# Residual x added in the up stage, four staging buffers in front, and group magnitudes summed by column quarters

## The chip, the cores and the metric

The kernel runs on the 8 cores of one Trainium2 chip. Each core works on 1024 of the 8192 token rows and on all weights; the cores exchange nothing. The metric is the device time of the slowest core in microseconds. TensorE multiplies matrices, VectorE and ScalarE do element-wise work, GpSimd and SyncE here only issue DMA transfers.

## The reference, cut to what matters

One transformer layer in two parts, each on a layer-normed x and each added to x. In the first part all four weights but the up weight go through ternary rounding with one scale for the whole matrix; in the second part the scale is one per group of 64 weights.

```python
def _weight_quant(w):                     # qkv_w, o_w, ffn_down_w
    scale = 1.0 / jnp.maximum(jnp.mean(jnp.abs(w)), 1e-05)
    return jnp.clip(jnp.round(w * scale), -1, 1) / scale
# first part, on n = layernorm(x), 16 heads of 128, blocks of 256 tokens
h = rmsnorm(n, attn_norm_w);  q, k, v = bitlinear(h, qkv_w)   # rope on q and k
x1 = n + bitlinear(softmax(q k / sqrt(128), causal) v, o_w)
gate, val = split(rmsnorm(x1, ffn_norm_w) @ ffn_up_w.T)
x = x + x1 + bitlinear(silu(gate) * val, ffn_down_w)
# second part, on layernorm(x) = z
def ternary_quant(w, g=64):
    w_g = w.astype(bfloat16).reshape(-1, g)
    scale = jnp.clip(jnp.mean(jnp.abs(w_g), axis=-1, keepdims=True), 1e-08, None)
    return jnp.clip(jnp.round(w_g / scale), -1, 1) * scale
gate, up = split(z @ ternary_quant(w_gate_up).T)
x = x + rms_norm(silu(gate) * up) @ ternary_quant(w_proj).T
```

## The kernel before

The program is written engine by engine; every order is written out by hand, and semaphores tie the engines. SBUF is one arena whose regions are reused from stage to stage. Weights come in units of 1 MB (128 partitions x 2048 float32).

Stage 1, until about 195 us: all 48 QKV units are read once for the mean magnitude. SyncE and ScalarE issue the loads into an eight-buffer ring (`mring`), ScalarE sums magnitudes (L795), VectorE and TensorE make the layer norm and its transposes. The norm weight `anw` is read as a full 128 x 2048 tile, and the rope tables (`cosS`, `sinS`) are read in the middle of the loop.

Stage 2, to about 700 us: 96 slots on TensorE, a slot being 16 matmuls of 512 columns. In each group of 24 slots, 8 make V tiles (L557) and 16 make Q and K tiles (L581). Attention (scores L470 to L476, transposes, values) is pushed in between the slots (`at_start`, `at_middle`). A QKV unit n is read again into `fst`, a ring of two buffers, and is rounded at slot `u_slot(n)`: scaled (ScalarE L814, or VectorE for V units), then turned into signs (L823). The same two buffers also take the 16 units of wo twice: once for their mean (`om_slot`, VectorE L994, all in slots 0 to 16), once for rounding (`or_slot`). The order of these loads is the list `seq`; load j waits until the user of load j - 2 is done.

Stage 3, slots 96 to 127: the output projection (L598). For each of eight token tiles SyncE loads x again, ScalarE normalizes it (L853), VectorE adds the projection; SyncE stores the result (y1) in HBM. Stage 4 is the up projection (L622), 64 units in 128 halves, with SiLU on ScalarE (L896) and products and maxima on VectorE; in its gaps ScalarE reads the 32 down units for their mean through two buffers (`dn_mean`).

Stage 5 is the down projection in four column blocks w of 512 (L659, the last one L687). VectorE first scales and rounds the 32 activation tiles (the `dn_rnd` loop), and TensorE follows it in block 0. GpSimd's queue brings, for each token tile tc and block w, x and then y1 on top of it (an accumulating transfer) into `x2_row`, in the order tc, w; `dn_evac(w, tc)` (L1303) adds the PSUM tile to it. The first eviction of a block waits for all eight tiles of that block.

Stages 6 and 7 are gate-up (128 units) and projection (64 units). ScalarE makes the magnitudes (`abs_of`, L923) and the signs (`sign_of`, L928) of a unit. TensorE sums magnitudes over a group with a block matrix of ones: the group runs over 4 (gate-up) or 8 (projection) partitions and over the k tiles of the unit, so `group_sum` (L676) is 16 matmuls of 128 columns or 8 of 256 into one bank. VectorE (`finish`) turns the sums into scales and builds the rounded unit in five dependent steps. Then TensorE multiplies: `gu_half` (L711), two halves of 16 matmuls of 512 columns, or the 64 matmuls of L748. The sums of unit u + 1 are made right before the matmuls of unit u. SiLU, squares (`square_of`) and their accumulation (`acc_of`) run beside.

## Time and profile before

| | |
|---|---|
| time, median of 3 runs | 3087.42 us (3086.56 to 3090.73) |
| the profiled execution, its own time | 3087.49 us |
| span of its slowest core (core 1) | 3085.9 us; all cores 3075.3 to 3085.9 |
| TensorE matmul busy | 2765.0 us, 90% |
| VectorE / ScalarE busy | 55% / 50% |
| DMA | 501 MB, mean 162 GB/s |

A busy share alone says little here, since the stages have different limits. What counts in each stage is which engine waits and for what; the chain that ended last and the waits of TensorE tell this.

### The profile page before, as it was taken

How to read it: one execution, taken by the hardware profiler on the slowest of the kernel's cores; microseconds unless marked ns; L12 is line 12 of the kernel's file. 1: busy time of each engine (PE TensorE's matmuls, PEld its weight loads, DVE VectorE, ACT ScalarE, POOL GpSimd, SP SyncE). 2: the span in 40 equal slices, each digit the busy share in tenths (PEclk: the TensorE clock that was granted, in tenths of full speed). 3: DMA queues.
4: the chain of work that ended last, by engine and by line, in shares of the span. 5: the costliest groups of instructions: out<-in, count | busy, mean ns of one | idle time of the engine just before them, and what ended most of it. 6: DMA issues, size and time to landing. Idle time of an engine off the chain costs nothing.

```text
span 3085.9 us, 45794 instructions; the slowest of 8 cores (3075.3 to 3085.9 us)
## 1 busy us (share of the span) xinstructions
PE 2765.0 (90%) x17190; PEld 1557.2 (50%) x17190; DVE 1700.3 (55%) x2343; ACT 1554.9 (50%) x1447; POOL 134.8 (4%) x205
## 2 busy tenths in 40 slices
PE   0048999998999999739999999999999999999999
PEld 0023444444444444314445555555555557888888
DVE  3556565665422222622456666666666666565565
ACT  4773667743222221535446666666666665444443
POOL 0000000000000000140000000000000000010000
PEclk9989999999999999879999999999999999999999
DMA  9976445415477766694433333333333334455552
GB/s 309 340 247 223 151 152 196 158 51 155 111 173 170 175 157 137 170 267 141 164 137 137 137 133 132 134 136 137 137 137 137 136 134 150 156 183 172 164 164 97
DMA packets 97129, 501.23 MB, mean 162 GB/s; under 512 B 10256, under 2 KB 26768, under 8 KB 47504
## 3 DMA queue, kind: packets, MB, share of 16 engines
q1 hardware_dynamic: 69632, 396.58, 37.3%
q0 software_dynamic: 23824, 76.56, 11.5%
q10 hardware_dynamic: 3456, 25.17, 2.4%
q8 instruction: 140, 2.29, 0.3%
q14 instruction: 77, 0.63, 0.1%
HBM read 506.66 MB, written 25.17 MB: 172 GB/s over the span
## 4 chain that ended last, share of the span: by engine, by line
PE 77%; DMA 12%; ACT 4%; DVE 3%; issue 3%; POOL 0%; SPq 0%; ACTq 0%; DVEq 0%; POOLq 0%
PE pall L711 29%; PE pall L622 14%; PE pall L748 14%; DMA arena<-wqkv_u 6%; PE pall L676 6%; PE pall L659 4%; DMA arena<-x 3%; PE pall L598 3%; PE pall L557 2%; DMA arena<-wo_u 2%; PE pall L687 1%; PE pall L581 1%; DVE arena L994 1%; ACT arena L823 1%; ACT arena L814 1%
## 5 line engine op out<-in xcount | busy, mean ns | idle before, releaser
L711 PE MATMUL pall<-arena 128*128 128x512 bf16 x4096 | 907.2, 380 | 0.2 <-issue 0.2
L988 DVE TENSOR_TENSOR arena<-arena 128x2048 bf16<-128x2048 bf16 (+3 forms) x736 | 828.4, 1133 | 77.8 <-DVE arena L988 33.5
L923 ACT ACTIVATE arena<-arena 128x2048 bf16<-128x2048 f32 x192 | 366.7, 1910 | 568.3 <-DVE arena L988 566.6
L711 PEld LDWEIGHTS pall<-arena 128*128 128x128 bf16 x4096 | 395.9, 98 | 454.8 <-issue 3.1
L748 PE MATMUL pall<-arena 128*128 128x256 bf16 x4096 | 459.1, 273 | 0.0
L622 PE MATMUL pall<-arena 128*128 128x512 bf16 x2048 | 444.4, 380 | 0.7 <-DVE arena L1061 0.7
L748 PEld LDWEIGHTS pall<-arena 128*128 128x128 bf16 x4096 | 401.6, 98 | 47.2
L928 ACT ACTIVATE arena<-arena 128x2048 bf16<-128x2048 f32 x192 | 366.5, 1909 | 48.5 <-PE pall L711 39.1
L988 DVE TENSOR_TENSOR arena<-arena,pall 128x512 f32<-128x512 f32 (+1 forms) x322 | 203.9, 682 | 323.3 <-PE pall L622 320.5
L622 PEld LDWEIGHTS pall<-arena 128*128 128x128 bf16 x2048 | 200.7, 98 | 242.9 <-issue 3.1
L985 DVE TENSOR_SCALAR arena<-pall 128x128 bf16<-128x128 f32 (+2 forms) x195 | 64.9, 333 | 419.5 <-PE pall L676 417.3
L581 PE MATMUL pall<-arena 128*128 128x512 bf16 x1024 | 238.0, 387 | 7.9 <-DVE arena L984 6.0
L659 PE MATMUL pall<-arena 128*128 128x512 bf16 x768 | 169.9, 384 | 58.7 <-DVE arena L1303 46.4
L439 PE MATMUL pall<-arena 128*128 128x128 bf16 x576 | 50.9, 241 | 190.5 <-DVE arena L984 180.4
L896 ACT ACTIVATE arena<-pall 128x512 f32<-128x512 f32 x64 | 38.2, 597 | 339.4 <-PE pall L622 339.4
L676 PE MATMUL pall<-arena 128*128 128x128 bf16 (+1 forms) x2560 | 201.6, 230 | 3.0 <-ACT arena L923 2.0
L676 PEld LDWEIGHTS pall<-arena 128*128 128x128 bf16 x2560 | 174.9, 98 | 39.2 <-issue 3.7
L985 DVE TENSOR_SCALAR arena<-arena 128x1 f32<-128x1 f32 (+4 forms) x145 | 89.2, 620 | 151.7 <-ACT arena L779 65.6
L581 PEld LDWEIGHTS pall<-arena 128*128 128x128 fp8e4 x1024 | 99.3, 99 | 121.3 <-issue 17.5
L659 PEld LDWEIGHTS pall<-arena 128*128 128x128 bf16 x768 | 75.4, 99 | 154.3 <-issue 67.0
L439 PEld LDWEIGHTS pall<-arena 128*128 128x128 bf16 x576 | 42.9, 109 | 209.8 <-issue 199.5
L557 PE MATMUL pall<-arena 128*128 128x512 fp8e4 x512 | 125.0, 398 | 22.8 <-DVE arena L988 10.9
(107 smaller groups left out, 2014.5 us busy)
## 6 DMA issues: line engine op xcount, KB each, us to landing
arena<-wgu_u SPq DMA_DIRECT2D x128, 1024.0 KB, 4.9
arena<-wqkv_u SPq DMA_DIRECT2D x64, 1024.0 KB, 5.9
arena<-wdn_u SPq DMA_DIRECT2D x64, 1024.0 KB, 6.7
arena<-wpr_u SPq DMA_DIRECT2D x64, 1024.0 KB, 5.0
arena<-wo_u SPq DMA_DIRECT2D x32, 1024.0 KB, 5.7
arena<-wup_u POOLq DMA_DIRECT2D x64, 512.0 KB, 6.9
arena<-wqkv_u ACTq DMA_DIRECT2D x24, 1024.0 KB, 11.9
arena<-x SPq DMA_DIRECT2D x16, 1024.0 KB, 8.8
```

The costliest lines, as they stand in the source:

```text
L439: i = e.transpose(dst[:, j * 128:(j + 1) * 128], src[:, j * 128:(j + 1) * 128], identb)
L557: mm = e.matmul(pm[ti][:], actT[:, k, tc, :], tern[(12 * G + kq) % 8][:, kk * 512:(kk + 1) * 512], start=k == 0, stop=k == KD - 1)
L581: mm = e.matmul(pm[s % 4][:], kc(tern[n % 8])[:, k, :], actT[:, k, th * 4:th * 4 + 4, :].rearrange("p t c -> p (t c)"), start=k == 0, stop ...
L622: mm = e.matmul(pm[up_bank(u, th)][:], kc(upr[u % 4])[:, k, :], actT[:, k, th * 4:th * 4 + 4, :].rearrange("p t c -> p (t c)"), start=k == ...
L659: mm = e.matmul(pm[tc][:], svq_t(k)[:, tc * 128:(tc + 1) * 128], dnq[qd][:, kk * 512:(kk + 1) * 512], start=k == 0, stop=k == DN_K - 1)
L676: mm = e.matmul(pm[b][:, 0:cw(u)], quad if u < NGU else octm, kcu(u, wab[u % 2])[:, k, :], start=k == 0, stop=k == kw(u) - 1)
L711: mm = e.matmul(pm[o % 5][:], kc(wqg[u % 3])[:, k, :], svq_t(k)[:, th * 512:(th + 1) * 512], start=k == 0, stop=k == KD - 1)
L748: mm = e.matmul(pm[tc // 2][:, (tc % 2) * 256:(tc % 2 + 1) * 256], h2_t(8 * ch + kk)[:, tc * 128:(tc + 1) * 128], kcu(u, wqg[u % 3])[:, kk ...
L923: e.activation(out=wab[u % 2], in_=stg[n % 2], func=AF.Abs).then_inc(S("tw_abs"), 1)
L928: e.activation(out=wqg[u % 3], in_=stg[u % 2], func=AF.Sign).then_inc(S("tw_sgn"), 1)
L985: return e.tensor_scalar(out=out, in0=in0, scalar1=s1, scalar2=s2, op0=op0, op1=op1)
L988: return e.tensor_tensor(out=out, in0=a, in1=b, op=op)
```

## The change

Group sums: the sums are made in two steps. `part_sum` multiplies with a 128 x 32 matrix of ones blocks (every fourth column of the old one) and gives each quarter of the unit's columns its own 32 PSUM partitions; half of the k tiles lie side by side in 256 columns, and two rounds add up. VectorE (`fold`) reduces the 8 or 4 k tiles to one column each, scales by 1/64 and spreads the result, with a mask, to a bf16 tile; one matmul (`join_sum`) brings it to all partitions. ScalarE makes SiLU before the signs, and squares one half at a time into one bank.

Residual: SyncE loads x during the up stage, VectorE adds it to the rows in SBUF, and the sum (x2) is stored in place of y1. In the down stage there is one load per piece, in the order w, tc. The down units' means use one buffer.

Front: the staging ring has four buffers until slot 44, three until 68, then two. The wo means go to slots 5 to 35, and the wo rounding to slots 40 to 80. The two passes of ScalarE's rounding lie one slot apart. The first two V slots of a group do two tiles over two k steps each. `anw` comes as one row that TensorE spreads; the rope tables come after the loop.

```diff
 def u_slot(n):
-        return 82 + n - 44 if n >= 44 else 2 * n - 6
+        return 81 + n - 44 if n >= 44 else 2 * n - 7
 def or_slot(k):
-        return 19 + 4 * k
+        return 40 + 8 * k // 3
 def om_slot(i):
-        return i * 10 // 12 if i < 12 else (11, 13, 15, 16)[i - 12]
+        return 5 + 2 * i
...
+    STG, used, count = {}, {}, {}
+    for j, (slot, kind, i) in enumerate(seq):
+        free = 4 if slot < 44 else 3 if slot < 68 else 2
+        k = min(range(free), key=lambda q: used.get(q, -1))
+        STG[kind, i] = (k, count.get(k, 0), seq[used[k]][1:] if k in used else None)
+        used[k] = j
+        count[k] = count.get(k, 0) + 1
...
 # SyncE, up stage
+            e.dma_start(out=stg[0], in_=wdn_u[n]).then_inc(S("dm_ld"), 16)
+            if 1 <= n <= NTC:
+                if n > 1:
+                    e.wait_ge(S("x2_add"), n - 1)
+                    x2_store(e, n - 2)
+                e.dma_start(out=stg[1], in_=x_in[(n - 1) * 128:n * 128, :]).then_inc(S("xa_ld"), 16)
 # GpSimd, down stage
-        for j in range(32):
-            tc, w = j // 4, j % 4
-            e.wait_ge(S("dn_rnd"), j + 1)
-            e.dma_start(out=x2_row(tc)[:, w, :], in_=x_in[...]).then_inc(S("xp_ld%d" % (j % 4)), 16)
-            if j >= 2:
-                residual_add(e, j - 2)
+        for w in range(4):
+            if w:
+                e.wait_ge(S("dn_t"), 64 * (w - 1) + 8)
+            for tc in range(NTC):
+                e.wait_ge(S("dn_rnd"), 4 * tc + w + 1)
+                e.dma_start(out=x2_row(tc)[:, w, :], in_=x2_hbm[...]).then_inc(S("x2r_ld%d" % w), 16)
...
 # TensorE, V slots
+            if kind == "v" and th == 0 and j < 2:
+                for kq in range(2):
+                    e.wait_ge(S("rnd"), rnd_n["u", 12 * a + kq])
+                    if kq:
+                        at_middle(s)
+                    for ti in (2 * j, 2 * j + 1):
+                        v_tile(s - j, a, th, kq, ti)
...
-        def group_sum(u):
-            e.wait_ge(S("tw_abs"), u + 1)
-            b = 5 if u < NGU or u % 2 == 0 else 4
-            for k in range(kw(u)):
-                mm = e.matmul(pm[b][:, 0:cw(u)], quad if u < NGU else octm, kcu(u, wab[u % 2])[:, k, :],
-                              start=k == 0, stop=k == kw(u) - 1)
-            mm.then_inc(S("gs_mm"), 1)
+        def part_sum(u):
+            e.wait_ge(S("tw_abs"), u + 1)
+            if u:
+                e.wait_ge(S("gs_fd"), u)
+            block32 = (quad if u < NGU else octm).rearrange("p (g r) -> p g r", r=4)[:, :, 0]
+            nk, nc4 = kw(u) // 2, cw(u) // 4
+            for i in range(2):
+                for j in range(4):
+                    mm = e.matmul(pm[5][32 * j:32 * j + 32, 0:256].rearrange("p (k c) -> p k c", k=nk), block32,
+                                  kcu(u, wab[u % 2])[:, nk * i:nk * i + nk, nc4 * j:nc4 * j + nc4], start=i == 0, stop=i == 1)
+            mm.then_inc(S("gs_pt"), 1)
+        def join_sum(u):
+            e.wait_ge(S("gs_cp"), u + 1)
+            if u:
+                e.wait_ge(S("tern"), u)
+            e.matmul(pm[6 if u < 3 else 7][:, 0:cw(u)], join, spread[:, 0:cw(u)], start=True, stop=True).then_inc(
+                S("gs_mm"), 1)
...
         for u in range(2, NGU):
             e.wait_ge(S("tern"), u + 1)
-            group_sum(u + 1)
+            join_sum(u + 1)
             gu_half(u, 0)
+            part_sum(u + 2)
             gu_half(u, 1)
...
 # ScalarE
             abs_of(n)
-            sign_of(n)
             if u % 2:
                 silu_of((u - 1) // 2)
+            sign_of(n)
-            if v == 4:
+            if v == 6:
                 e.wait_ge(S("r3s"), 1)
...
 # VectorE, up stage
+            if 2 <= m2 < 2 + NTC:
+                t = m2 - 2
+                e.wait_ge(S("xa_ld"), 16 * (t + 1))
+                tt(ctx_row(t), ctx_row(t), stg[1].rearrange("p (g c) -> p g c", g=8), ALU.add).then_inc(S("x2_add"), 1)
 # VectorE, group sums
+        def fold(u):
+            c = cw(u) // 4
+            e.wait_ge(S("gs_pt"), u + 1)
+            red(folded[:, 0:c], pm[5][:, 0:256].rearrange("p (k c) -> p c k", c=c), ALU.add).then_inc(S("gs_fd"), 1)
+            e.wait_ge(S("gs_fd"), u + 1)
+            stt(spread[:, 0:cw(u)].rearrange("p (q c) -> p q c", q=4), folded[:, 0:c].unsqueeze(1).broadcast_to([128, 4, c]),
+                1.0 / 64.0, (qmg if u < NGU else qmp).rearrange("p (q c) -> p q c", q=4), ALU.mult, ALU.mult).then_inc(
+                    S("gs_cp"), 1)
 # VectorE, down block 3
-            if tc == 3:
+            if tc == 2:
+                fold(0)
+            if tc == 4:
                 finish(0)
-            if tc == 6:
+                fold(1)
+            if tc == 7:
                 finish(1)
```

## Rows read from the trace of the kernel before

**Rows 1.** The page, its head: the slowest core, and busy time by engine.

```profile
span 3085.9 us, 45794 instructions; the slowest of 8 cores (3075.3 to 3085.9 us)
...
PE 2765.0 (90%) x17190; PEld 1557.2 (50%) x17190; DVE 1700.3 (55%) x2343; ACT 1554.9 (50%) x1447; POOL 134.8 (4%) x205
```

**Rows 2.** The page, the chain that ended last, by line, as shares of the span.

```profile
PE pall L711 29%; PE pall L622 14%; PE pall L748 14%; DMA arena<-wqkv_u 6%; PE pall L676 6%; PE pall L659 4%; DMA arena<-x 3%; PE pall L598 3%; PE pall L557 2%; DMA arena<-wo_u 2%; PE pall L687 1%; PE pall L581 1%; DVE arena L994 1%; ACT arena L823 1%; ACT arena L814 1%
```

**Rows 3.** The chain in order of time: start us, us, what. Gate-up, then projection.

```profile
2104.52 6.91 PE pall L711 x32
2112.32 6.91 PE pall L711 x32
...
2799.27 6.99 PE pall L748 x64
2807.13 6.99 PE pall L748 x64
```

**Rows 4.** Busy us (instructions) of PE, PEld, DVE, ACT, POOL; PEclk; DMA share; GB/s.

```profile
2080.00:2140.00 60.00, 60.00 (x375) 31.11 (x373) 40.12 (x53) 36.67 (x32) 0.00 (x0) 1.00 0.38 134
```

**Rows 5.** Groups by line and shape: busy us, mean ns | idle before, releaser.

```profile
L994 DVE TENSOR_REDUCE arena<-pall 128x2 f32<-128x256 f32 x32 | 13.5, 422 | 66.1 <-PE pall L476 66.1
...
L985 DVE TENSOR_SCALAR arena<-pall 128x128 bf16<-128x128 f32 x128 | 37.4, 292 | 245.5 <-PE pall L676 245.5
...
L985 DVE TENSOR_SCALAR arena<-pall 128x256 bf16<-128x256 f32 x64 | 27.1, 424 | 171.8 <-PE pall L676 171.8
...
L988 DVE TENSOR_TENSOR arena<-arena 128x1024 f32<-128x1024 f32 x34 | 41.6, 1225 | 3.3
...
L711 PEld LDWEIGHTS pall<-arena 128*128 128x128 bf16 x4096 | 395.9, 98 | 454.8 <-issue 3.1
```

**Rows 6.** Timeline of TensorE in the score matmuls: start us, us, what.

```profile
275.34 0.39 PE L470 MATMUL pall<-arena 64*128 64x256 bf16 x2
275.67 0.23 PE L472 MATMUL pall<-arena 128*128 128x128 bf16 x1
275.83 0.28 PE L474 MATMUL pall<-arena 64*128 64x128 bf16 x2
```

**Rows 7.** Timeline of TensorE in the QKV stage, with [idle before, releaser].

```profile
223.04 15.73 PE L557 MATMUL pall<-arena 128*128 128x512 fp8e4 x64 [7.69 <-DVE arena L984]
...
287.38 0.56 PE L534 MATMUL pall<-arena 128*128 128x1 f32 x2 [6.79 <-DVE arena L994]
...
331.67 5.41 PE L557 MATMUL pall<-arena 128*128 128x512 fp8e4 x16 [4.03 <-DVE arena L988]
```

**Rows 8.** Waits of TensorE, whole span: us in total, times, longest us.

```profile
PE pall L659 <- DVE arena L1303: 46.4, 1, 46.4
...
PE pall L557 <- DVE arena L988: 10.9, 4, 4.0
PE pall L439 <- ACT arena L836: 8.0, 5, 2.3
```

**Rows 9.** Timeline and chain in the down stage: block 0, rounding, block 1.

```profile
1327.43 13.97 PE L659 MATMUL pall<-arena 128*128 128x512 bf16 x64 [0.67 <-DVE arena L985]
...
1328.53 0.69 DVE L985 TENSOR_SCALAR arena<-arena 128x1024 bf16<-128x1024 f32 x1
...
1387.77 112.04 PE pall L659 x512
```

**Rows 10.** DMA issues by line: KB each, median us from issue to landing.

```profile
arena<-x POOLq DMA_DIRECT2D x32, 256.0 KB, 9.1
```

**Rows 11.** Busy us by stretch of stage 1, columns as in rows 4.

```profile
100.00:120.00 20.00, 1.86 (x16) 1.62 (x16) 10.26 (x15) 12.59 (x16) 0.00 (x0) 1.00 1.00 344
```

**Rows 12.** Timeline of TensorE in the output projection.

```profile
765.48 1.01 PE L439 MATMUL pall<-arena 128*128 128x128 bf16 x8 [9.24 <-DVE arena L984]
```

**Rows 13.** Timeline of TensorE before the first gate-up unit and early in the projection.

```profile
1569.82 1.01 PE L668 MATMUL pall<-arena 128*128 128x128 bf16 x8 [5.23 <-DVE arena L1319]
...
2607.93 1.03 PE L676 MATMUL pall<-arena 128*128 128x256 bf16 x8 [1.98 <-ACT arena L923]
```

More of the change, by code:

```diff
@@ L306, in cw @@
         return 128 if n < NGU else 256
+    join, qmg = V(2592, 128, 128, BF16), V(2848, 128, 128, BF16)
+    qmp = stats[:, 256:384].bitcast(BF16)
+    spread, folded = PV(197.25, 128, 256, BF16), V(3648, 128, 64, F32)
     def kcu(n, ap):
@@ L440, in turn @@
             i.then_inc(sem, 1)
-        e.wait_ge(S("const_ld"), 96)
         e.wait_ge(S("ones"), 6)
+        e.wait_ge(S("anw_ld"), 16)
+        for w in range(4):
+            e.matmul(pm[w][:], ones128[0:1, :], anw_row[:, w * 512:(w + 1) * 512], start=True, stop=True).then_inc(
+                S("anw_bc"), 1)
+        e.wait_ge(S("const_ld"), 80)
         for t in range(NTC):
@@ L696, in tensor @@
             if tc == 2:
-                group_sum(0)
-            if tc == 5:
-                e.wait_ge(S("tern"), 1)
-                group_sum(1)
+                part_sum(0)
+            if tc == 3:
+                join_sum(0)
+            if tc == 4:
+                part_sum(1)
+            if tc == 6:
+                join_sum(1)
         z_tr(NTC - 2, 1)
@@ L720, in tensor @@
         z_tr(NTC - 1, 1)
-        group_sum(2)
+        join_sum(2)
         e.wait_ge(S("z_cp"), 16)
         gu_half(0, 1)
+        part_sum(3)
         gu_half(1, 1)
@@ L736, in tensor @@
                 e.wait_ge(S("gu_h2"), 2 * HFF_K)
-            if u + 1 < NTW:
-                group_sum(u + 1)
+            join_sum(u + 1)
             if v == 2:
@@ L1012, in ln_bf16 @@
             ts(hb, hraw[t % 2], MAGIC, None, ALU.subtract).then_inc(S("ln_hb"), 1)
+        for w in range(4):
+            e.wait_ge(S("anw_bc"), w + 1)
+            C(e.tensor_copy(anw_s[:, w * 512:(w + 1) * 512], pm[w][:]))
+        e.wait_ge(S("const_ld"), 80)
         for t in range(NTC):
```

283 lines of the change are left out of this document (160 added, 123 removed).

## The prediction

> **What bounds the kernel now.** I read the page first, for its span and the busy shares: TensorE is busy 90% of 3085.9 us, VectorE and ScalarE about half [rows 1]. The chain that ended last says the same by line: the two matmul lines of the second feed-forward (L711, L748) hold 43%, the first one's L622 14%, the group sums of L676 nearly 6%, and two DMA lines 10% [rows 2]. So the span is TensorE's work and the places where it waits, and every edit has to be read for one of three things: matmul time taken off, a TensorE wait taken off, or bytes taken off the DMA-bound start.
>
> The largest repeated thing is the unit of the gate-up and projection stages. The chain in order of time shows 32 matmuls of 512 columns in 6.91 us, and the next such block 7.80 us after the first: the 0.89 us between are the 16 matmuls of `group_sum`. In the projection it is 6.99 in 7.86: 0.87 us for 8 matmuls of 256 columns [rows 3]. TensorE does not wait there, and its granted clock is full (2.4 GHz), while VectorE is busy 40.12 of 60 us [rows 4].
>
> The waits of TensorE come from three places: the start of the QKV stage (7.69, 6.79 and 4.03 us in the rows shown, and 6.05 us at 244.82 of the same form as the first) [rows 7], the block boundaries and the softmax [rows 8], and 46.4 us in one piece in the down stage, for the first eviction (L1303) [rows 8].
>
> **Part 1, group sums.** Removed per unit: 0.89 us (gate-up) or 0.87 us (projection). Added: eight matmuls of 256 columns, each on 32 output partitions, four quarters of the PSUM partitions in turn, and one full matmul (`join_sum`). Terms:
> - `join_sum`: 0.89/16 = 0.056 us for 128 columns, 0.87/8 = 0.109 us for 256 [rows 3].
> - Changing the array's shape. The score matmuls of before change between 64 and 128 rows of the array. Two of 256 columns and 64 rows start at 275.34, the next at 275.67: 0.33 us, of which 2 x 0.109 are columns; L472 to L474 takes 0.16 where 128 columns take 0.056 [rows 6]. That is 0.10 to 0.11 us per change. `part_sum` changes to 32 output partitions and back: 0.21 us. That this change costs as much as the one of rows is my estimate from these rows.
> - The eight matmuls. No row has quarters side by side. Lower bound: four run together, 2 x 0.109 = 0.218 us. Next bound: load and matmul pairs start no faster than the 0.056 us of the 16 pairs of today, 8 x 0.056 = 0.445. If quarters are not side by side at all: 8 x 0.109 = 0.872. I take the middle of the first two, 0.33, since they write different partitions and have different weights.
> Gate-up: 0.89 - 0.33 - 0.21 - 0.056 = 0.29 us x 126 units = 37. Projection: 0.87 - 0.33 - 0.21 - 0.109 = 0.22 x 63 = 14. **Sum -51 us**, with -72 at 0.218 and +51 at 0.872.
>
> The Trainium skill ("TensorEngine Tiling (Array Packing)", Restrictions and Gotchas) says that column tiling gives up Fast Weight Load, which speaks against this edit. By "TensorE: Matmul & The Clock Gate" (LDWEIGHTS; start-to-start floor) 32 columns load in 27 ns and matmuls start at least 25 ns apart; eight of each one after another would be an estimated 0.42 us, near my second bound, and the part would give 34 us. Its packing model (Part 3) has four tiles in little more than the time of one, near the first bound.
>
> What hides the VectorE work: `fold` adds a reduction of 256 PSUM elements, 0.42 us (the row for 128x256), a spread of 128 to 256 elements, at most the 0.29 to 0.42 us of today's first step of `finish`, and about 0.15 us of waits between [rows 5]: 0.8 to 1.0 us. VectorE waits for group sums 245.5 us over 128 units, 1.92 us a unit, and 171.8 over 64 = 2.68 [rows 5]. The unit shrinks by 0.3. So 0.7 us of cover is left in gate-up and 1.5 in the projection. If `fold` took 1 us more than I say, gate-up would grow by some 0.3 x 126 = 38 us. The `join_sum` at the head of a unit waits for `gs_cp` and holds both gate-up halves behind it; `part_sum` waits for `tw_abs` and `gs_fd` between the halves, some 3.5 us after the unit's start, when ScalarE's absolute value is done. The reordering of Sign, SiLU and squares on ScalarE costs nothing: ScalarE is busy about 37 of 60 us, and its wait is for VectorE. The move of the r3s step from v = 4 to 6 takes off the 1.98 us wait at 2607.93 and the half clock behind it: **-3 us** (0 to -4) [rows 13].
>
> **Part 2, x added in the up stage.** Today 32 pairs of 256 KB transfers run through GpSimd's queue (x, then y1 accumulated onto it), each pair in line behind `xp_ld`, and the first eviction needs the last of them. TensorE has block 0 done at about 1341.4 (1327.43 + 13.97) and goes on only at 1387.77, after 46.4 us of waiting, and runs the next 512 matmuls in 112.04 where 512 x 0.216 = 110.6 would do [rows 8, 9]. After: one plain load per piece, the eight of column block 0 first; the eighth waits for rounding 29, which ends at about 1329.2 (the third before the last), and lands 9.1 us later, 1338.3, by the page's landing time of today's x pieces [rows 9, 10]. TensorE needs the first eviction at 1341.4. So the wait is gone entirely: **-47 us** (bounds -40, if the load is late by one more landing time, and -48). Next in line is ScalarE's rounding of the down weights, 4.1 us for TensorE's 6.9, so nothing takes its place. The other 24 loads sit on GpSimd behind `dn_t`, with the `join` constants and the stores of `xo1` behind them; they are needed 55 us later.
>
> The addition moves to the up stage: 8 tensor_tensor of 2048 float32, 2 x 1.23 = 2.45 us each, 20 us on VectorE [rows 5], plus 8 loads and 8 stores of 1 MB on SyncE's queue between the down-weight loads, which now have one buffer. TensorE has eight banks, some 27 us, ahead of a late VectorE, whose load there is a quarter of the time. Cost 0; if the cover were gone, 20 us. The y1 stores leave the output-projection stage: one of them runs against the x load behind which TensorE waits 9.24 us [rows 12]. The load stays, so **-3 us** (0 to -10).
>
> **Part 3, start and QKV stage.** The first stage moves 344 GB/s with its DMA share at 1.00 [rows 11]. The 1 MB of anw becomes 8 KB and the 1 MB of cos and sin moves behind it: 2.1 MB / 344 GB/s = **-6 us** (0 to -6). Four TensorE matmuls and four VectorE copies for anw lie under that stage's DMA time.
> QKV: the wo sums (2.3 us each, each behind a load in a two-buffer ring) are spread over slots 5 to 35, and the ring has four buffers. That takes off 7.69 + 6.05 + 6.79 us of waits and the half clock (1.2 GHz) behind them: 64 matmuls in 15.73 where 13.8 do; and 2.9 us in the same way behind the wait at 244.82 [rows 7]. V tiles in pairs of banks give VectorE a slot more before bank 2 is wanted: the 10.9 us of waits at L557, and the half clock, 16 matmuls in 5.41 for 3.46, three times 1.95 [rows 7, 8]. Together 31.5 + 10.6 = 42. Splitting ScalarE's two rounding passes over two slots halves the 8.0 us behind the exponentials [rows 8]: 4. Against it: in slots 16 to 23 VectorE has, per two slots of 9.3 us, rope 4.0, maxima 1.45, eviction 0.95, a first pass 1.3 and now 2.3 for a wo sum: 10.0; four times 0.6 = 2.5 lost, 1 at slot 37 for the mean, and 2.5 for half clock behind both: 6. **-40 us** (-15 to -55).
> The last block of the down stage: today `finish(1)` delays the last eviction, TensorE waits 5.23 us and then runs slowly; the new order puts it behind, but more steps follow: **-3 us** (0 to -7) [rows 13].
>
> **Sum.** -51 - 3 - 47 - 3 - 6 - 40 - 3 = -153 us, against the profiled execution's own 3087.5 us (span 3085.9 and 1.6 around it; the median of the runs is 3087.4): **2935 us**.
>
> **Rivals.**
> - Pair pace: load and matmul pairs at 0.056 us bound `part_sum` at 0.445. Then 0.18 x 126 + 0.11 x 63 = 29 us gained instead of 51: 2957. For it: no row has pairs faster. The skill's missing fast load points the same way. It lies inside my main range.
> - Quarters not side by side: 0.872 us, +51: 3037. For it: nothing in the trace of before runs two matmuls at once. Against it: nothing forbids it.
> - VectorE full in slots 5 to 35: QKV gains 15, not 40: 2960. For it: the 10.0 us in 9.3 above.
> - Slower than before: weight loads in the new shape are not hidden. They take 98 ns each today under the matmuls [rows 5]; exposed, 8 x (0.098 + 0.109) = 1.66, plus 0.21 and 0.056 = 1.92 us against 0.89: +1.03 x 126 + 1.11 x 63 = +200, less the 102 of the other parts: 3185. It decides from about 1.2 us per `part_sum`, where the loss eats the 102. For it: each quarter needs its own load. Against it: loads overlap matmuls everywhere in this trace.
> That the change doesn't do what it says would show as the 46.4 us wait still there; the load order and waits leave little room for that.
>
> **How the numbers follow.** Chances: forecast with its own spread (2895 to 2958, pair pace among it) 0.73; VectorE full 0.10; quarters one after another 0.12; loads exposed 0.03; rest 0.02. Low end 2890: -72 in part 1 and -55 in QKV would give 2899, with 9 us more for the small terms. High end 2995: the forecast with part 1 at nothing and QKV at -30. Left out are the cases above. A measurement of this kernel can tell 0.2% (6 us) from no change. Faster 0.95, same 0.01, slower 0.04.
>
> **What would show it.** Gate-up blocks 7.5 us apart (7.8 or more: part 1 fails; under 7.45: full overlap), projection 7.64; no wait at the first down eviction and TensorE on at about 55 us after block 0 began; TensorE waits of 200 to 340 under 10 us; VectorE's wait for group sums still above 0.5 us a unit. The forecast is wrong above all if one `part_sum` takes more than 0.75 us, or if VectorE's wait in gate-up is gone.

## The result, and the profile after

The kernel after the change takes 2959.16 us (median of four runs, 2957.01 at the least) beside 3089.07 us of the kernel before on the same chip: a ratio of 0.958, 95% interval 0.9558 to 0.9601. Forecast were 2935 us (2890 to 2995). The profiled execution took 2957.01 us, its span is 2955.5. In some executions the cores of one die show a lower granted clock and take longer: medians here are of all executions, ratios leave these out, and where cores 4 to 7 of a profile show it (e_front) the stages are read from cores 0 to 3.

The page of the kernel after, its head and the chain that ended last [rows 1, 2]:

```profile
span 2955.5 us, 45481 instructions; the slowest of 8 cores (2941.0 to 2955.5 us)
...
PE 2696.8 (91%) x16366; PEld 1420.4 (48%) x16366; DVE 1848.5 (63%) x2739; ACT 1542.1 (52%) x1447; POOL 106.2 (4%) x176
...
PE pall L764 30%; PE pall L805 15%; PE pall L657 11%; PE pall L616 7%; PE pall L694 4%; DMA arena<-wqkv_u 4%; DMA arena<-wdn_u 3%; PE pall L633 3%; PE pall L586 3%; PE pall L717 2%; PE pall L737 2%; DMA arena<-wo_u 1%; DVE arena L1050 1%; PE pall L459 1%; DVE arena L1053 1%
```

The lines have new numbers: gate-up L764, projection L805, group sums L717 (`part_sum`) and L727 (`join_sum`), V tiles L586, Q and K L616, output projection L633, up L657, down L694 and L737. VectorE has 148 us more to do, TensorE 68 us less. Two things stand out. Group sums went from 6% of the chain to 2%. And "DMA arena<-wdn_u" is in it with 3%: waits for these loads are in no step of the forecast.

Where the 130.4 us went, by the first matmul of each stage on the slowest core of either profile (core 1 before, core 6 after):

| stage | before | after | change | forecast |
|---|---|---|---|---|
| until the first V tile | 200.1 | 197.8 | -2.3 | -6 |
| QKV with attention | 465.9 | 437.1 | -28.8 | -40 |
| output projection | 144.1 | 139.9 | -4.2 | -3 |
| up | 452.7 | 469.3 | **+16.6** | 0 |
| maxima of the product | 18.2 | 18.3 | +0.1 | |
| down, blocks 0 to 2 | 218.6 | 170.8 | -47.8 | -47 |
| down, block 3 | 71.0 | 67.6 | -3.4 | -3 |
| gate-up | 1002.9 | 957.1 | -45.8 | -37 |
| projection | 512.4 | 497.6 | -14.8 | -14 - 3 |
| sum | | | -130.4 | -153 |

The cores agree on this: the means over all eight are -3.9 for the start, -26.6 for QKV and +15.4 for the up stage.

**Gate-up and projection.** The chain in order of time, one unit of each [rows 3]:

```profile
2104.06 0.35 PE pall L717 x8
2104.41 3.56 PE pall L764 x16
2107.97 0.06 PE pall L727
2108.03 3.45 PE pall L764 x16
2111.48 0.35 PE pall L717 x8
...
2803.65 0.35 PE pall L717 x8
2804.00 3.60 PE pall L805 x32
2807.60 0.11 PE pall L727
2807.71 3.49 PE pall L805 x32
2811.20 0.35 PE pall L717 x8
```

A gate-up unit takes 7.42 us (7.80 before), a projection unit 7.55 (7.86). The eight quarter matmuls take 0.35 us with one change of shape in it; the other change is in the 3.56 us behind them (3.45 without). Busy times by stretch, then by shape VectorE's reduce of `fold` in gate-up and the first step of `finish` in gate-up and projection, with what it waited for [rows 4, 5]:

```profile
2080.00:2140.00 60.00, 60.00 (x333) 26.36 (x332) 48.45 (x74) 38.39 (x34) 0.00 (x0) 1.00 0.39 141
...
L1059 DVE TENSOR_REDUCE arena<-pall 128x32 f32<-128x256 f32 x128 | 53.5, 418 | 0.0
...
L1049 DVE TENSOR_SCALAR arena<-pall 128x128 bf16<-128x128 f32 x128 | 37.3, 291 | 105.4 <-PE pall L727 105.4
...
L1049 DVE TENSOR_SCALAR arena<-pall 128x256 bf16<-128x256 f32 x64 | 27.1, 424 | 96.6 <-PE pall L727 96.6
```

TensorE is busy all 60 us. VectorE went from 40.1 to 48.5 of 60, and still waits for `join_sum`: 105.4 us over the 128 gate-up units, 0.82 us a unit, and 96.6 over 64 units of the projection, 1.51. The cover held.

**Down stage.** The chain [rows 9] now reads

```profile
1303.06 1.08 issue
1308.84 124.48 PE pall L694 x576
1433.32 13.81 PE pall L737 x64
```

576 matmuls run on end: the last 64 of block 0 and the 512 of blocks 1 and 2. The 46.4 us between them are gone.

**TensorE's waits.** Whole span [rows 8], the largest behind those for VectorE's copies (L1049) before the transposes (L459; 163.7 us, nearly all in the first stage, 180.4 before):

```profile
PE pall L657 <- ACT arena L962: 13.6, 4, 6.3
PE pall L694 <- DVE arena L1050: 12.3, 5, 9.8
PE pall L459 <- ACT arena L900: 10.9, 4, 5.1
PE pall L616 <- DVE arena L1049: 8.6, 2, 7.6
PE pall L717 <- ACT arena L989: 6.4, 1, 6.4
```

The first and the last are new: TensorE waits for SiLU in the up stage, and once for ScalarE's magnitudes in the projection.

**Up stage.** Busy times by stretch, of the kernel before and of the one after; the last two columns are the DMA share and GB/s:

```profile
840.00:900.00 60.00, 60.00 (x280) 27.20 (x278) 16.68 (x27) 16.60 (x21) 4.22 (x8) 1.00 0.72 165
900.00:960.00 60.00, 60.00 (x280) 27.20 (x278) 15.39 (x25) 14.93 (x21) 4.76 (x9) 1.00 0.67 154
```
```profile
840.00:900.00 60.00, 60.00 (x279) 27.18 (x278) 19.76 (x22) 8.54 (x11) 4.23 (x8) 1.00 1.02 248
900.00:960.00 60.00, 46.38 (x206) 20.12 (x205) 21.96 (x28) 11.40 (x15) 3.70 (x7) 0.94 1.03 254
```

The DMA engines had a third to spare there; after the change they have nothing. VectorE, for which the forecast reckoned cover, is busy a third of the time. The timeline of the kernel after shows how the load reaches TensorE:

```profile
903.39 1.91 ACT L955 ACTIVATE arena<-arena 128x2048 f32<-128x2048 f32 x1 [16.75 <-DMA arena<-wdn_u]
905.30 1.06 ACT L962 ACTIVATE arena<-pall 128x512 f32<-128x512 f32 x2
...
906.02 13.97 PE L657 MATMUL pall<-arena 128*128 128x512 bf16 x64 [2.40 <-ACT arena L962]
```

ScalarE stands 16.75 us in `dn_mean` (L955) before its unit has landed. Its queue is in order, so two SiLUs (L962) wait behind it, and TensorE finds no free bank. Four such waits (2.40, 3.20, 1.71 and 6.30 us) make the 13.6; a lower granted clock behind them (0.94 in that stretch) is the likely source of the remaining 3 us.

**QKV.** Between 200 and 400 TensorE has no wait at all, where it had 26.8 us, and its granted clock is 1.00, where it was 0.93: about 40 us, an estimate from these figures (26.8, and 0.07 of 200). Behind 400, until the output projection, its waits rose from 16.4 to 23.1 us and the clock fell from 0.97 to 0.95. The larger ones are 2.37 us at 412.80, 2.62 at 483.29, 5.10 at 530.73, and the longest, here with VectorE's rows before it:

```profile
560.30 1.29 DVE L1050 TENSOR_SCALAR arena<-arena 128x2048 f32<-128x2048 f32 x1 [11.07 <-DMA arena<-wo_u]
561.50 2.72 DVE L1049 TENSOR_SCALAR arena<-pall,arena 128x512 bf16<-128x512 f32 x4
...
562.39 3.57 PE L616 MATMUL pall<-arena 128*128 128x512 bf16 x8 [7.58 <-DVE arena L1049]
```

It is the same form as the one of before [rows 7], at another place: VectorE stands 11.07 us for a wo unit, with four evictions behind it. These waits for wo add up to 46.3 us on VectorE (31.0 for the rounding before the change, and 25.4 for the means, which are gone).

### The profile page after: what moved, and what is told of

Same layout as the page of the kernel before. It is cut to its first block, busy times and chain, and to the rows that moved or that the text cites. A ratio compares the mean times of both kernels' runs of the same rounds, so it can differ in the third digit from the quotient of the medians.

```text
span 2955.5 us, 45481 instructions; the slowest of 8 cores (2941.0 to 2955.5 us)
## 1 busy us (share of the span) xinstructions
PE 2696.8 (91%) x16366; PEld 1420.4 (48%) x16366; DVE 1848.5 (63%) x2739; ACT 1542.1 (52%) x1447; POOL 106.2 (4%) x176
## 2 busy tenths in 40 slices
DMA packets 93629, 500.31 MB, mean 169 GB/s; under 512 B 9905, under 2 KB 26417, under 8 KB 43105
## 3 DMA queue, kind: packets, MB, share of 16 engines
q10 hardware_dynamic: 3456, 25.17, 2.5%
HBM read 505.75 MB, written 25.17 MB: 180 GB/s over the span
## 4 chain that ended last, share of the span: by engine, by line
PE 81%; DMA 9%; issue 4%; DVE 3%; ACT 2%; SPq 0%; ACTq 0%; DVEq 0%; POOLq 0%
PE pall L764 30%; PE pall L805 15%; PE pall L657 11%; PE pall L616 7%; PE pall L694 4%; DMA arena<-wqkv_u 4%; DMA arena<-wdn_u 3%; PE pall L633 3%; PE pall L586 3%; PE pall L717 2%; PE pall L737 2%; DMA arena<-wo_u 1%; DVE arena L1050 1%; PE pall L459 1%; DVE arena L1053 1%
## 5 line engine op out<-in xcount | busy, mean ns | idle before, releaser
L1053 DVE TENSOR_TENSOR arena<-arena 128x2048 bf16<-128x2048 bf16 (+4 forms) x744 | 846.8, 1145 | 139.6 <-DMA arena<-x 60.6
L764 PE MATMUL pall<-arena 128*128 128x512 bf16 x4096 | 915.4, 380 | 3.6 <-DVE arena L1053 2.6
L764 PEld LDWEIGHTS pall<-arena 128*128 128x128 bf16 x4096 | 385.4, 98 | 468.1 <-issue 31.3
L989 ACT ACTIVATE arena<-arena 128x2048 bf16<-128x2048 f32 x192 | 364.7, 1899 | 199.7 <-DVE arena L1053 199.7
L805 PE MATMUL pall<-arena 128*128 128x256 bf16 x4096 | 466.3, 273 | 0.0
L657 PE MATMUL pall<-arena 128*128 128x512 bf16 x2048 | 447.1, 381 | 14.3 <-ACT arena L962 13.6
L805 PEld LDWEIGHTS pall<-arena 128*128 128x128 bf16 x4096 | 396.1, 98 | 58.2 <-issue 12.4
L657 PEld LDWEIGHTS pall<-arena 128*128 128x128 bf16 x2048 | 200.7, 98 | 259.2 <-issue 21.2
L1007 ACT ACTIVATE pall<-arena 128x512 f32<-128x512 bf16 x128 | 77.0, 601 | 344.1 <-DVE arena L1053 337.7
L616 PE MATMUL pall<-arena 128*128 128x512 bf16 x1024 | 234.2, 384 | 8.6 <-DVE arena L1049 8.6
L459 PE MATMUL pall<-arena 128*128 128x128 bf16 x576 | 51.7, 243 | 174.9 <-DVE arena L1049 163.7
L1049 DVE TENSOR_SCALAR arena<-pall 128x128 bf16<-128x128 f32 (+1 forms) x193 | 64.5, 334 | 202.0 <-PE pall L727 202.0
L694 PE MATMUL pall<-arena 128*128 128x512 bf16 x768 | 168.4, 382 | 12.3 <-DVE arena L1050 12.3
L1056 DVE SCALAR_TENSOR_TENSOR arena<-arena 128x128 bf16<-128x128 f32 (+4 forms) x272 | 143.6, 537 | 26.3 <-ACT arena L929 4.6
L616 PEld LDWEIGHTS pall<-arena 128*128 128x128 fp8e4 x1024 | 98.7, 99 | 119.7 <-issue 13.4
L1059 DVE TENSOR_REDUCE arena<-pall 128x32 f32<-128x256 f32 (+4 forms) x258 | 114.3, 453 | 64.4 <-PE pall L500 60.7
L962 ACT ACTIVATE arena<-pall 128x512 f32<-128x512 f32 x64 | 37.0, 591 | 206.8 <-PE pall L657 206.8
L955 ACT ACTIVATE arena<-arena 128x2048 f32<-128x2048 f32 x32 | 61.0, 1906 | 149.8 <-DMA arena<-wdn_u 149.8
L459 PEld LDWEIGHTS pall<-arena 128*128 128x128 bf16 x576 | 43.4, 109 | 194.8 <-issue 183.3
```

What stands on the lines that cost most here:

```text
L459: i = e.transpose(dst[:, j * 128:(j + 1) * 128], src[:, j * 128:(j + 1) * 128], identb)
L616: mm = e.matmul(pm[s % 4][:], kc(tern[n % 8])[:, k, :], actT[:, k, th * 4:th * 4 + 4, :].rearrange("p t c -> p (t c)"), start=k == 0, stop ...
L657: mm = e.matmul(pm[up_bank(u, th)][:], kc(upr[u % 4])[:, k, :], actT[:, k, th * 4:th * 4 + 4, :].rearrange("p t c -> p (t c)"), start=k == ...
L694: mm = e.matmul(pm[tc][:], svq_t(k)[:, tc * 128:(tc + 1) * 128], dnq[qd][:, kk * 512:(kk + 1) * 512], start=k == 0, stop=k == DN_K - 1)
L764: mm = e.matmul(pm[o % 5][:], kc(wqg[u % 3])[:, k, :], svq_t(k)[:, th * 512:(th + 1) * 512], start=k == 0, stop=k == KD - 1)
L805: mm = e.matmul(pm[tc // 2][:, (tc % 2) * 256:(tc % 2 + 1) * 256], h2_t(8 * ch + kk)[:, tc * 128:(tc + 1) * 128], kcu(u, wqg[u % 3])[:, kk ...
```

## The experiments

All ratios are to the kernel before, as measured beside each. Stage lengths are as in the table.

**Each part alone.** `e_front`: the kernel before with the staging ring, the new slots, the V pairs, `anw` and the rope tables. `e_x2`: with the addition of x in the up stage. `e_gs`: with `part_sum`, `fold`, `join_sum` and ScalarE's order. Their edits are those of the diff, one part each.

> The kernel before with the front alone: one-row anw, rope tables after the loop, the four-buffer ring, the spread wo means, the later wo rounding, V tiles in pairs of banks; group sums and residual as before. From the two traces the start and QKV stages together became 31 us shorter (until the output projection begins: 666.0 to 634.9). Theory A (the three parts act on different stages and add up): 31 us less than before, 0.990, and nothing after the output projection's start moves. Theory B (the front's gain needed the other parts, or is paid back later): less than 20 us gained, with the difference in a later stage. My prediction's step (46 us) is refuted if it stays near 31.

> The kernel before with the residual part alone: x added in the up stage, x2 stored, plain loads in the down stage, one buffer for the down units' means. Theory A: the down stage's 46.4 us wait goes (48 us less) and the up stage grows by 17, the output projection loses 3 to 4: sum 34 us less, 0.989. Theory B (what the prediction on record said): the additions are hidden, the growth of the up stage comes from something else in the change: 50 us less.

> The kernel before with the group sums alone. Theory A: gate-up units of 7.42 us for 7.80 and projection units of 7.55 for 7.86, so 48 + 20 = 68 us less, less some 7 us for the new wait of 6.4 us at the second projection unit and the half clock behind it, plus 4 for the r3s step's wait that goes: 65 us less, 0.979. Theory B (the shorter units come partly from the other parts, for instance through less DMA): 7.5 us or more per gate-up unit, under 55 us.

| | ratio | interval | what changed, by stage |
|---|---|---|---|
| e_front | 0.9914 | 0.9888 to 0.994 | QKV 436.4, all others as before |
| e_x2 | 0.9884 | 0.9862 to 0.9907 | down 170.7, output projection 140.2, up 470.1 |
| e_gs | 0.9783 | 0.9755 to 0.9812 | gate-up 955.4, projection 497.9, down block 3 69.3 |

The stages of e_front are those of core 3. The three ratios give 26.6 + 35.8 + 67.0 = 129 us of 3089; the whole change gave 130. Theory A held in all three. The intervals leave each of the three some 8 us either way, so the ratios alone say little of the sum; the stage lengths say it more closely, and by them the parts add. The 17 us lost in the up stage come with e_x2 alone. In e_front the wait for the last eviction's data (47.0 us) still stands in the down stage, so the 47 us belong to e_x2 as well: it gains 47.9 + 3.9 and loses 17.4.

**What the up stage lost, and what for.** First the kernel after without x there: SyncE stores the rows as they are (x is left out of x2), the means keep their one buffer.

```diff
 # SyncE
-                if n > 1:
-                    e.wait_ge(S("x2_add"), n - 1)
-                    x2_store(e, n - 2)
-                e.dma_start(out=stg[1], in_=x_in[(n - 1) * 128:n * 128, :]).then_inc(S("xa_ld"), 16)
...
+                e.wait_ge(S("o_ev"), 32)
+                x2_store(e, n - 1)
 # VectorE
...
-                tt(ctx_row(t), ctx_row(t), stg[1].rearrange("p (g c) -> p g c", g=8), ALU.add).then_inc(S("x2_add"), 1)
```

> The changed kernel without the x loads and the additions in the up stage (x is left out of the residual; the rows are still stored and loaded again, and the down means keep their one buffer). It tells apart what made the up stage 17 us longer. Theory A (the x loads and stores fill the DMA engines for 150 us, so the down-unit loads land late, ScalarE waits for them ahead of its SiLU and TensorE stalls): the up stage falls back by about 17 us. Theory B (the one buffer for the down means does it by itself): the up stage stays 10 to 17 us longer than in the kernel before.

Measured: 0.9519 (0.9497 to 0.954), up stage 452.5 us, and DMA share back to 0.84 in the second stretch:

```profile
840.00:900.00 60.00, 59.74 (x275) 27.20 (x279) 15.82 (x25) 14.58 (x18) 4.25 (x8) 1.00 1.01 260
900.00:960.00 60.00, 59.68 (x274) 27.20 (x279) 18.23 (x29) 15.35 (x20) 4.78 (x9) 1.00 0.84 191
```

ScalarE's wait for down units is 46.4 us there and 149.8 in the kernel after. So one buffer alone costs nothing; the loads of x (8 MB) or VectorE's additions, which are left out with them, do, and v_up below settles which. From 840 to 900 the share is full there too (1.01), without a long wait behind it: a short full stretch is survived. Then x at half the pace, an addition in every second of VectorE's steps:

```diff
+    X_AT = {0: 0, 1: 1, 4: 2, 6: 3, 8: 4, 11: 5, 13: 6, 16: 7, 17: 8}
...
 # VectorE
-            if 2 <= m2 < 2 + NTC:
-                t = m2 - 2
+            if m2 % 2 == 1 and m2 < 2 * NTC:
+                t = m2 // 2
```

> The changed kernel with the x loads, additions and stores of the up stage at half the rate: one token tile every 27.6 us, over 16 steps of VectorE instead of 8, the first load right after the first down unit. Theory A (DMA engines over-filled in the first 150 us): their share there falls from 1.04 to about 0.9, ScalarE's waits for down units and TensorE's 13.6 us go, and the kernel gains about 15 us over the changed one. Theory B (it is the order in SyncE's queue, a down load behind a wait for the addition, and not the rate): waits of the same kind stay and the gain is under 6 us.

Measured: 0.9537 (0.949 to 0.9583), 5 us by the medians, where 15 were expected of relief. ScalarE's waits for down units did not go (161.0 us between 775 and 1100, up to 18.6 each) and the DMA share is 0.94 and 1.00, so theory A fell in this form; but TensorE no longer waits for SiLU. It isn't the sum of ScalarE's waits that costs; how closely they follow one another may be, which is not shown. The up stage falls on every core, but not evenly: 452.5 to 452.8 us on three cores, 459.5 to 460.6 on four, and 468.6 on the slowest, whose TensorE now has a single wait, here behind VectorE's rows:

```profile
1025.66 2.29 DVE L1053 TENSOR_TENSOR arena<-arena 128x2048 f32<-128x2048 f32 x1 [15.32 <-DMA arena<-x]
1039.25 1.28 DVE L1053 TENSOR_TENSOR arena<-arena,pall 128x512 f32<-128x512 f32 x2 [11.30 <-DMA x_hbm<-arena]
...
1040.19 2.72 PE L657 MATMUL pall<-arena 128*128 128x512 bf16 x6 [12.55 <-DVE arena L1053]
```

The cause has moved. VectorE waits 15.32 us for the last x piece, adds it, and then waits 11.30 us for the store of that x2 row, since product 16 (`m == 16`) writes where the rows lay and waits in either kernel for all stores (`y1_st`, now `x2_st`). At half the pace the last addition stands in step 15, right before that product. So x must be through earlier. The third layout: x in two of three steps, few means loads beside it, and two buffers for them once x is through.

```diff
+    X_AT = (1, 3, 4, 6, 7, 9, 10, 12)
+    DM_AT = [4 + 3 * n for n in range(8)] + [27 + (n - 8) * 29 // 23 for n in range(8, NDN)]
...
 # SyncE
+        x_load(0)
+        mean_load(0)
+        for t, units in enumerate(((1,), (2,), (3,), (4,), (5,), (6,), (7,), (8,))):
+            e.wait_ge(S("x2_add"), t + 1)
+            x2_store(e, t)
+            if t + 1 < NTC:
+                x_load(t + 1)
+            for n in units:
+                mean_load(n)
...
 # ScalarE
-            if ndm < min(NDN, (i - 2) * NDN // 54):
+            if i in DM_AT:
 # VectorE
-            if 2 <= m2 < 2 + NTC:
-                t = m2 - 2
+            if m2 in X_AT:
+                t = X_AT.index(m2)
```

> The kernel after, with the traffic of the up stage laid out anew: the eight x pieces lie two in every three of VectorE's steps 1 to 12, the loads of the down units' means are slow while x is moved and dense behind it, and have two buffers once the x pieces are through. Theory A (the 17 us that the up stage lost are DMA time of a stretch in which too much is asked for at once, and the stretch can be relieved): TensorE's waits between 775 and 1050 fall to 6 us or less and the up stage takes 453 to 458 us, as before the change; time 2943 to 2948. Theory B (x2 brings 16 MB that must move and the stage's end now waits for the means or the products): the stage takes 465 us or more, time above 2955.

Measured: 0.9521 (0.9508 to 0.9535), 2943.29 us. The up stage takes 452.5 to 453.4 us on all eight cores, and ScalarE's waits for down units are short:

```profile
840.00:900.00 60.00, 59.74 (x274) 27.20 (x279) 22.43 (x28) 10.78 (x15) 4.78 (x9) 1.00 0.94 237
900.00:960.00 60.00, 59.69 (x274) 27.20 (x279) 22.54 (x31) 10.68 (x15) 4.78 (x9) 1.00 0.89 224
...
ACT arena L971 <- DMA arena<-wdn_u: 49.7, 11, 8.4
```

The same bytes and the same additions, no loss: theory A, and not the additions. x in the up stage does come free, but not at the pace at which the change asks for it. The layout slows the means' loads beside x as well and gives them a second buffer behind it; what each of the three does alone wasn't run.

**What `part_sum` costs, and why.** Three kernels, all of them the kernel after with one edit. The order of the loops, so that a quarter's two matmuls follow each other:

```diff
-            for i in range(2):
-                for j in range(4):
+            for j in range(4):
+                for i in range(2):
```

> The changed kernel with the two loops of the partial sums exchanged: both rounds of one quarter of the PSUM partitions stand next to each other, then the next quarter. Same eight matmuls, same result. Theory A (quarters run side by side, matmuls on the same quarter do not): a pair takes 2 x 0.107 us, and the next quarter can start only with the second of the pair before it, so the eight take about 5 x 0.107 = 0.53 us instead of 0.22: +0.3 us x 190 units = 60 us more than the changed kernel, gate-up units of 7.7 us. Theory B (the time of the block is mode change and issue, whatever runs side by side): within 10 us of the changed kernel.

Two changes of shape more, by a full matmul of 128 columns between the rounds, whose result nobody uses:

```diff
+                if i == 0:
+                    e.matmul(pm[5][:, 256:384], identb, octm, start=False, stop=False, skip_group_check=True)
```

> The changed kernel with one full 128-column matmul (into unused columns, its result is not read) between the two rounds of every partial sum, so the array changes its shape four times a unit instead of two. Theory A (a change costs 0.105 us as in the score matmuls, and the rounds cannot overlap across it): +0.21 for two changes, 0.056 for the matmul, and up to 0.1 for the lost overlap of the rounds: 0.27 to 0.37 us x 190 = 50 to 70 us more than the changed kernel. Theory B (a change costs nothing by itself; the 0.43 us of the block are its columns and its issue): 10 to 20 us more.

And all eight on the first quarter's 32 partitions, in the order of v_order (the sums of three quarters of the columns are left out):

```diff
...
-                    mm = e.matmul(pm[5][32 * j:32 * j + 32, 0:256].rearrange("p (k c) -> p k c", k=nk), block32,
+                    mm = e.matmul(pm[5][0:32, 0:256].rearrange("p (k c) -> p k c", k=nk), block32,
```

> The kernel after, with the eight matmuls of part_sum all writing the same 32 output partitions (the first quarter), one quarter's two after the other. The sums of the other three quarters of the columns are left out of the scales by this. It asks whether the gain of part 1 needs quarters side by side in the array. Theory A (they run at once because they stand on different output partitions): on one quarter they run one after another, 8 x 0.107 = 0.86 us in place of 0.22, +0.64 us in each of 126 gate-up and 63 projection units = +120 us; the gate-up blocks stand 8.0 us apart, the time is 3080. Theory B (the pace comes from something else, such as 32 rows of output being quick by themselves): block distance 7.4 us as in the kernel after, time 2959.

| | ratio | interval | gate-up | projection |
|---|---|---|---|---|
| v_order | 0.9591 | 0.9508 to 0.9674 | 958.4 | 499.1 |
| v_switch | 0.9743 | 0.9685 to 0.98 | 992.3 | 515.9 |
| v_onequarter | 0.9989 | 0.9977 to 1.0 | 1038.9 | 537.5 |

TensorE's timeline of v_order and of v_switch, then the chain of v_onequarter:

```profile
2108.46 0.43 PE L717 MATMUL pall<-arena 128*32 128x256 bf16 x8
2108.82 3.41 PE L764 MATMUL pall<-arena 128*128 128x512 bf16 x15
```
```profile
2102.44 0.31 PE L717 MATMUL pall<-arena 128*32 128x256 bf16 x4
2102.68 0.23 PE L720 MATMUL pall<-arena 128*128 128x128 bf16 x1
2102.84 0.31 PE L717 MATMUL pall<-arena 128*32 128x256 bf16 x4
2103.08 1.25 PE L766 MATMUL pall<-arena 128*128 128x512 bf16 x5
```
```profile
2235.48 0.99 PE pall L717 x8
2236.48 3.56 PE pall L764 x16
...
2243.54 0.99 PE pall L717 x8
```

- v_order: 0.36 us a block, for 0.35 in the kernel after, and the stages stay within 1.5 us. The order makes no difference; theory A fell: a second matmul on a quarter that is still busy doesn't hold back those on the next quarters.
- v_switch: L720 to the next L717 is 0.16 us, of which 0.056 are columns, so a change is 0.105 us; from the first L717 to L720 it is 0.24, so four quarters are 0.135. By stage (992.3 - 957.1)/126 = 0.28 and (515.9 - 497.6)/63 = 0.29 us a unit: 0.056 and two changes of 0.11 to 0.12. The estimate of the forecast, taken from the score matmuls [rows 6], holds (theory A).
- v_onequarter: 0.99 us in place of 0.35, blocks 8.06 us apart. Less one change it is 0.885, and eight times 0.109 [rows 3] is 0.872: without other partitions the matmuls run one after another. The loss of 81.8 + 39.9 = 122 us in the two stages takes back nearly all that the whole change gave. Here the rival of quarters one after another is seen at its price (0.885 us for its 0.872), and the gain of part 1 is shown to need quarters side by side.

**wo behind V.** The rounding of wo over slots 40 to 90 in place of 40 to 80:

```diff
-        return 40 + 8 * k // 3
+        return 40 + 10 * k // 3
```

> The changed kernel with the rounding of wo spread over slots 40 to 90 instead of 40 to 80. Theory A (what was left of the QKV stage's waits, some 25 us between 400 and 570 us, comes from the three-buffer ring: wo and QKV loads on it land just behind their use, VectorE and ScalarE wait and the exponentials are late): DMA waits of VectorE there fall and the stage gets 6 to 12 us shorter. Theory B (VectorE's own work in the attention slots sets the pace): no change beyond 3 us.

Measured: 0.9548 (0.9491 to 0.9605), which overlaps the interval of the kernel after. The QKV stage takes 434.1 us on the slowest core, 432.5 in the mean of eight (437.1 and 434.9). Other kernels here with the QKV code of the kernel after have means of 434.2 to 437.6, so 2 to 3 us is not much more than their spread; v_best below, with this edit too, has 432.8, under all of them as well. That is within the 3 us of theory B and short of the 6 of theory A. VectorE's waits for wo fall from 46.3 to 32.6 us: a third of that wait buys 2 to 3 us. Some of the remaining QKV loss is of this kind, how much of it isn't settled.

**The new wait in the projection.** ScalarE's rows of the kernel after, and TensorE's:

```profile
2465.21 0.60 ACT L1007 ACTIVATE pall<-arena 128x512 f32<-128x512 bf16 x1 [5.00 <-DVE arena L1053]
2465.75 1.89 ACT L989 ACTIVATE arena<-arena 128x2048 bf16<-128x2048 f32 x1
...
2467.90 0.62 PE L717 MATMUL pall<-arena 128*32 128x256 bf16 x8 [6.37 <-ACT arena L989]
2468.45 4.97 PE L805 MATMUL pall<-arena 128*128 128x256 bf16 x32
```

The last square (L1007) waits for VectorE's last product and accumulation, and the magnitudes (L989) that `part_sum` needs stand behind it. The edit puts that square behind the next unit's, and `fold` before the accumulations:

```diff
 # ScalarE
-        for i in range(1, 4):
+        for i in range(1, 3):
...
+            if v == 2:
+                square_of(HFF_K - 1, 1)
...
 # VectorE
-            if u != NGU:
-                fold(u + 2)
+            fold(u + 2)
...
-                fold(u + 2)
```

> The kernel after, with the last square of SiLU's product moved behind the second magnitude and sign of the projection, and the fold ahead of the last accumulation. Theory A (the wait of 6.37 us of the first projection unit after its second, and the half clock behind it, 1.4 us, come from ScalarE's order there): the wait falls under 2 us and the projection stage takes 490 to 492 us for 497.6, time 2952. Theory B (the wait is for data that is late by itself): stage 496 or more, time 2957 to 2961.

Measured: 0.9559 (0.9541 to 0.9577), so its interval too overlaps that of the kernel after; but the stage shows it: 490.5 to 490.8 us on all eight cores, 497.6 to 498.4 without the edit. The row there is

```profile
2466.39 0.41 PE L717 MATMUL pall<-arena 128*32 128x256 bf16 x8 [0.77 <-ACT arena L989]
2466.74 3.67 PE L805 MATMUL pall<-arena 128*128 128x256 bf16 x32
```

5.6 us of wait and 1.3 us of half clock are gone: theory A, 7.1 us. The wait was for the magnitudes, which the square held back; what the moved `fold` adds wasn't run by itself.

**A version that beats both.** v_up, v_or and v_sq together, no other edit.

> The two edits before this one together, and the rounding of wo in slots 40 to 90. If all three gains add (up stage 12 to 17 us, projection 6 to 8, QKV 3): 2933 to 2940. If the DMA traffic only moves from one stretch to another: 2948 or more.

Measured: 2933.7 us median, 2929.15 at the least, ratio 0.9483 (0.9469 to 0.9496). That is 25.5 us under the kernel after by the medians, 27.9 by the shortest executions and 30 by the ratios, whose intervals leave 7 and 4 us either way; the stages say 15.8 + 7.0 + 2.1 = 25. Its slowest core has the up stage at 453.5 and the projection at 490.6; QKV is 432.8 in the mean of the eight, but 437.8 on the slowest core.

## Why the forecast was right, and where it wasn't

The sign and the range were right, and so were the mechanisms of the group sums and of the down stage; the time is 24 us above the forecast and just above the 2958 where its main case ended. It lies beside two rivals, pair pace (2957) and VectorE full (2960), but neither came true: one time can hide several errors, and the steps must be read one by one. Some luck is in it too: 8.8 us more gained in gate-up covers part of what other steps lost. By the steps:

- **Part 1, eight quarter matmuls.** Forecast 0.33 us, the middle between 0.218 and 0.445. Measured: 0.35 less one change is 0.245, next to the lower bound of four side by side. The gate-up unit shrank by 0.38 us in place of 0.29. So the term was mis-sized: -48 us in 126 gate-up units (the stage -45.8, as its first units wait) and -20 in 63 projection units, where 37 and 14 were forecast. The rival of pair pace fell, and with it the prediction's estimate of 0.42 us for one pair after another: eight pairs in 0.245 us are 0.03 us a pair in the mean. The Trainium skill ("TensorEngine Tiling (Array Packing)", Key Properties) says that tiles load and multiply independently and that changing the mode drains TensorE; the trace agrees with both, with 0.245 us for eight and 0.105 for a change. The loss of Fast Weight Load that the same page of the Trainium skill gives (Restrictions and Gotchas) doesn't show in these times.
- **`fold` and its cover.** 0.42 us for the reduce as forecast. VectorE's wait for group sums went from 1.92 to 0.82 us a gate-up unit and from 2.68 to 1.51 in the projection, where the forecast left 0.7 and 1.5.
- **r3s step.** Forecast -3 in the projection. The old wait of 1.98 us did go, but ScalarE's new order put 6.37 us and half clock ahead of the second unit; with the units' -20 the stage gained only 14.8. The forecast said that this reordering costs nothing, since ScalarE is busy 37 of 60 us. It looked at a steady stretch and not at the seam of the two stages, where the last square waits for VectorE.
- **Part 2, down stage.** Forecast -47, measured -47.8. TensorE goes on to block 1 without a wait; block 0 itself takes 60 us, since it follows VectorE's rounding, not the 55 that the forecast named as a sign.
- **Part 2, the addition in the up stage: "Cost 0; if the cover were gone, 20 us".** This is the step that failed: it cost 16.6 us. The cover named was VectorE's idle time and TensorE's eight banks, and both were there. What ran out was the DMA: 16 MB more (x in, x2 out), asked for within some 160 us, took a share of 0.7 to one of 1.0, at some 250 GB/s. The means' loads then took 14 us each to land, and ScalarE, in order, kept the SiLUs back. v_nox shows that the loss goes when x does, v_up that it goes with another pace of the same bytes. The forecast counted the instructions of the moved step, its DMAs too, but never set their bytes against the share that the stage had left.
- **Start.** Forecast -6, measured -2.3 (-3.9 in the mean of the cores). The bytes did go, but the last seven magnitude passes (L852), with one pass of L840 among them, stand end to end on ScalarE, 2.1 us each, with waits of under 0.2 us between them: ScalarE and not the DMA ends the stage, as it did before the change.
- **QKV.** Forecast -40 in a range of -15 to -55, measured -28.8; the kernel with this part alone has -29.6 in the mean of its cores 0 to 3 (433.2 for 462.8). The three waits of rows 7 went, and those of the V tiles for VectorE's products fell from 10.9 us [rows 8] to 1.7. The loss in slots 16 to 23 that the forecast feared did not come: VectorE is busy 38.40 of 40 us from 260 to 300, and TensorE doesn't wait. Until 400 us the stage gained about what was forecast, by the figures above. The miss lies behind: 23.1 us of waits for 16.4, and a lower clock. Two terms have it. Splitting ScalarE's rounding was to halve the 8.0 us of waits behind the exponentials; they are 10.9. And the sum left out the wo rounding, moved to slots 40 to 80 with a ring of three and then two buffers: VectorE waits 46.3 us for its loads, 31.0 before, and TensorE's 7.58 us stand behind one of them. That the other waits of that stretch come from it isn't shown. The edit moved a wait, and the forecast counted only where it left.
- **Last down block.** -3.4 for a forecast of -3.

In sum, against the forecast: 16.6 us more in the up stage, 11.2 in QKV, 3.7 at the start, 2.2 in the projection, 8.8 less in gate-up and 2.3 less in the small terms: 22.6, and the profiled execution stands 22 us above the 2935.

## What to carry to other kernels

A step that is moved to an "idle" stage brings bytes as well as instructions: set them against the DMA share of that stage, and ask which in-order queue stands behind the load that gets slower (here ScalarE's, with SiLU behind a mean), and which later step waits for the store that it brings (here product 16). Where it doesn't fit, it may fit at another pace: the same 16 MB cost 17 us or nothing. Small sums on TensorE gain from column quarters (0.245 us for what takes 0.885 on one quarter), but the two changes of shape around them cost 0.21 us, nearly as much again: put all such matmuls between one pair of changes.

## What the runs showed of the hardware that was not expected

- Eight quarter matmuls of 256 columns in 0.245 us, whether the two rounds of a quarter follow each other or stand four apart (0.36 and 0.35 us a block with one change): writing the same partitions twice on end costs nothing here, while all eight on the same partitions take 0.885. Their loads of 32 columns are hidden in that time.
- The DMA share stands at 1.02 with 248 GB/s in the up stage and at 0.99 with 347 in the first stage. By the view of the queues, GpSimd's queue has 45.6% of the engines between 840 and 960 for 8.55 of 30.17 MB (45.0% for 8.94 before the change), SyncE's 56.6% for 21.53 MB. GpSimd's transfers there turn the up weights from float32 to bf16, and the view counts what is written, 512 KB of each unit of 1 MB (the page of the profile has 505.75 MB read and 25.17 written in HBM for 500.31 MB moved, 31 MB apart, near the 64 halves of a unit): that is part of why its bytes look dear. The share tells that the engines are full; the GB/s don't.
